# Mixture of experts in 71 steps instead of 72, with the empty steps behind the first experts

### What is the reference?

```python
def _L1_ffn_ref(x, gate_w, rms_w, W1, W2, W3):     # E, K = 8, 2; DM, DE = 128, 352
    y = _rmsnorm(x, rms_w)
    logits = jnp.einsum('bsd,ed->bse', y, gate_w)
    vals, idx = jax.lax.top_k(logits, K)
    w = jax.nn.softmax(vals, axis=-1)
    w_full = jnp.einsum('bsk,bske->bse', w, jax.nn.one_hot(idx, E, dtype=x.dtype))
    up = jnp.einsum('bsd,end->bsen', y, W1)
    gate = jnp.einsum('bsd,end->bsen', y, W2)
    h = jax.nn.silu(up) * gate
    out = jnp.einsum('bsen,emn->bsem', h, W3)
    comb = jnp.einsum('bsem,bse->bsm', out, w_full)
    return x + comb
```

### Which lines change?

The number of steps falls from 72 to 71. The surplus of steps over blocks (extra) is given out one each to the first experts, as one more block behind their last; such a step (after is 1) reads the block of padding and carries the wait for the scatter of the step before. A first block right behind an empty step (keep is 0) loses that wait. The loop over six steps per turn ends at step 60 instead of 66, so that steps 60 to 70 stand as straight code behind it, where steps 66 to 71 did.

```diff
-NPAIR = 72
+NPAIR = 71
...
+            link(dve.memset(after[:], 0.0))
             link(dve.tensor_scalar(cnt2[:], cnt[:], 1.0 / PAIR, None, ALU.mult))
...
             link(dve.tensor_reduce(tiles[:], full[:], AX, ALU.add))
+            link(dve.tensor_reduce(total[:], tiles[:], AX, ALU.add))
+            link(dve.tensor_tensor(extra[:], iota[:, 0:E], total[:].to_broadcast([P, E]), ALU.add))
+            link(dve.tensor_scalar(extra[:], extra[:], float(NPAIR), None, ALU.is_lt))
+            link(dve.tensor_tensor(tiles[:], tiles[:], extra[:], ALU.add))
             link(dve.tensor_tensor_scan(last[:], onesf[:], tiles[:], 0.0, ALU.mult, ALU.add))
             row = lambda a: a[:].unsqueeze(1).to_broadcast([P, NPAIR, E])
+            link(dve.tensor_tensor(ends[:], last[:], extra[:], ALU.mult))
+            link(dve.tensor_tensor(full2[:], row(ends), iota[:, 1:NPAIR + 1].unsqueeze(2).to_broadcast([P, NPAIR, E]), ALU.is_equal))
+            link(dve.tensor_reduce(after[:, 1:NPAIR + 1], full2[:], AX, ALU.add))
+            dve.tensor_tensor(keep[:], after[:, 0:NPAIR], after[:, 1:NPAIR + 1], ALU.is_le)
...
-            dve.tensor_scalar(empty[:], ef[:], float(E), 32.0, ALU.is_ge, ALU.mult)
...
-            link(dve.tensor_scalar(rowf[:], rowf[:], float(E * CAP), None, ALU.min))
-            link(dve.tensor_tensor(firsts[:], firsts[:], empty[:], ALU.max))
+            link(dve.scalar_tensor_tensor(out=rowf[:], in0=after[:, 1:NPAIR + 1], scalar=float(E * CAP), in1=rowf[:], op0=ALU.mult,
+                                          op1=ALU.max))
+            link(dve.tensor_tensor(firsts[:], firsts[:], keep[:], ALU.mult))
+            link(dve.scalar_tensor_tensor(out=firsts[:], in0=after[:, 1:NPAIR + 1], scalar=32.0, in1=firsts[:], op0=ALU.mult, op1=ALU.max))
             link(dve.tensor_tensor(limf[:], firsts[:], turns[:], ALU.add))
...
-            lo, hi = unroll, NPAIR - unroll
+            lo, hi = unroll, unroll * (NPAIR // unroll - 1)
...
             for n in range(3):
-                pool.wait_ge(s_sc[n], 32 * NPAIR // 3)
+                pool.wait_ge(s_sc[n], 32 * len(range(n, NPAIR, 3)))
```

More of the change, by code:

```diff
@@ L1412, in mixer @@
         cmp, full2 = gb("cmp", [P, NPAIR, E]), gb("full2", [P, NPAIR, E])
-        ef, rel, e7, firsts, empty, rowf, limf = (gb(n, [P, NPAIR]) for n in ("ef", "rel", "e7", "firsts", "empty", "rowf", "limf"))
+        ef, rel, e7, firsts, keep, rowf, limf = (gb(n, [P, NPAIR]) for n in ("ef", "rel", "e7", "firsts", "keep", "rowf", "limf"))
+        total, extra, ends, after = gb("total", [P, 1]), gb("extra", [P, E]), gb("ends", [P, E]), gb("after", [P, NPAIR + 1])
         psM = ctx.enter_context(nc.psum_tensor("gt_psM", [P, 4, GT, E], F32))
```

### Where does the old version spend its time?

One profiled execution on the slowest core, in us unless ns is written; L12 is line 12 of the kernel. 1 busy time (PEld: TensorE's weight loads), 2 busy tenths in 40 slices (PEclk: granted clock), 3 DMA queues, 4 the chain that ended last, 5 costly groups with the idle time before them and its releaser, 6 DMA issues. The chain is left out here.

```text
span 1571.7 us, 31366 instructions
## 1 busy us (share of the span) xinstructions
PE 1105.9 (70%) x9304; PEld 724.4 (46%) x9305; DVE 977.3 (62%) x2496; ACT 811.0 (52%) x1797; POOL 846.4 (54%) x911
## 2 busy tenths in 40 slices
PE   1788888888768888849413725566542389999996
PEld 0333333334333333348402614444331278888885
DVE  2788887888768887648574338677754033333332
ACT  0477777777657776701120325656644145545552
POOL 1455555565545555334102533377877367777776
PEclk7799999999989999965555958676755699999998
DMA  4533333333333334146102434112112234444443
GB/s 108 164 89 90 96 90 91 89 90 90 91 82 90 90 96 107 49 151 216 67 0 68 99 78 137 32 46 99 61 53 96 57 52 64 66 64 62 67 64 38
DMA packets 101822, 131.37 MB, mean 84 GB/s; under 512 B 23763, under 2 KB 72723, under 8 KB 98499
## 3 DMA queue, kind: packets, MB, share of 16 engines
q0 software_dynamic: 40608, 44.17, 17.4%
q1 hardware_dynamic: 53042, 72.55, 15.0%
q10 hardware_dynamic: 8032, 12.93, 2.3%
HBM read 65.72 MB, written 63.33 MB: 82 GB/s over the span
## 5 line engine op out<-in xcount | busy, mean ns | idle before, releaser
L551 DVE TENSOR_REDUCE mx<-psS 128x2 f32<-128x768 f32 (+3 forms) x384 | 387.5, 1041 | 120.3 <-PE psS L442 118.9
L622 ACT ACTIVATE probs<-psE 128x512 f32<-128x512 f32 (+2 forms) x768 | 351.5, 523 | 129.0 <-PE psE L456 125.8
L344 POOL TENSOR_SCALAR_AFFINE_SELECT probs<-probs 128x512 f32<-128x512 f32 x256 | 161.5, 641 | 250.8 <-ACT probs L622 250.7
L2095 POOL DMA_INDIRECT out<-ex_y,ex_xg x144 | 224.3, 1557 | 110.2 <-DVE ex_y L2077 82.8
L456 PE MATMUL psE<-qop,kop 63*128 63x512 bf16 (+3 forms) x1024 | 186.5, 307 | 53.9 <-ACT probs L622 28.3
L468 PE MATMUL psY<-probs,vaug 128*32 128x512 f32 (+3 forms) x2048 | 168.2, 447 | 10.0 <-POOL probs L344 10.0
L1493 POOL DMA_INDIRECT expert_tab<-gt_table_rows,gt_idx x128 | 132.4, 1034 | 41.8 <-issue 39.4
L442 PE MATMUL psS<-kop,qop 61*128 61x128 bf16 (+3 forms) x1024 | 140.8, 307 | 0.0
L2077 DVE TENSOR_SCALAR ex_y<-ex_psY,ex_wc 128x128 f32<-128x128 f32 x144 | 43.9, 346 | 153.1 <-DMA out<-ex_y,ex_xg 107.8
L437 PE MATMUL psS<-maskq,spread 64*128 64x128 bf16 (+2 forms) x1536 | 115.2, 225 | 15.4 <-DVE mx L551 15.0
L2026 PE MATMUL ex_psY<-ah_w3s,ex_h 128*128 (+1 forms) x864 | 110.7, 278 | 13.3 <-DVE ex_h L2083 13.3
(11 more groups left out here) (317 smaller groups left out, 2260.6 us busy)
## 6 DMA issues: line engine op xcount, KB each, us to landing
y_scr<-ysb SPq DMA_DIRECT2D x64, 256.0 KB, 2.6
qkv_scr<-parts SPq DMA_DIRECT2D x32, 384.0 KB, 2.6
ex_xg<-expert_tab SPq DMA_DIRECT2D x72, 137.0 KB, 2.1
qop<-qkv_scr POOLq DMA_DIRECT2D x30, 192.0 KB, 4.8
kop<-qkv_scr POOLq DMA_DIRECT2D x30, 192.0 KB, 6.5
pj_num<-y_scr SPq DMA_DIRECT2D x16, 256.0 KB
pj_rec<-rec_scr SPq DMA_DIRECT2D x16, 256.0 KB
x_scr<-x_all ACTq DMA_DIRECT2D x16, 256.0 KB, 3.3
```

The source lines that it names most:

```text
L344: pool.affine_select(diag, diag, [[0, HG], [1, P]], ALU.is_ge, 0.0, base=0, channel_multiplier=-1).then_inc(s_msk, 1)
L551: dve.tensor_reduce(out, src, AX, ALU.max).then_inc(s_su, 1)
L622: act.activation(probs[st % 2][j][:, 2 * p + h0:2 * p + h0 + nh, :].rearrange("p h q -> p (h q)"), ring_bank(st, k)[:, 0:nh * W[j]], ACT.E ...
L2095: pool.indirect_dma_start(out, bass.IndirectOffsetOnAxis(ap=at, axis=0), y[m][:, a], None, compute_op=ALU.add)\
```

### How fast was the old version?

| | |
|---|---|
| median of 3 runs | 1573.73 us (1566.52 to 1575.48) |
| profiled execution | 1573.45 us, span 1571.7 us |
| busy share: PE, DVE, ACT, POOL | 70%, 62%, 52%, 54% |
| granted TensorE clock, whole span | 0.832 |
| granted TensorE clock, 1246 to 1400 us and 1400 to 1541 us | 0.99 and 1.00 |
| L2095, the scatter: 144 indirect DMAs | 224.3 us, 1557 ns each, 1254.8 to 1568.0 us |
| L2077, the scaling: 144 instructions | 43.9 us busy, 153.1 us of idle time before them |

### Faster or slower?

The kernel needs nearly the same time, 0.45% less.

The changed kernel took 1568.19 us (median of 6 runs, 1562.18 to 1569.56), the kernel before 1574.42 us in the runs taken beside it (6 runs, 1566.52 to 1576.55). The ratio is 0.9955, with a 95% interval from 0.9936 to 0.9973; 0.45% of 1574.42 us is 7.1 us; the two medians themselves lie 6.2 us apart. In a second timing (6 runs of the changed kernel beside 29 of the kernel before) the ratio was 0.9949 (0.9931 to 0.9968).

The account below looks back on a forecast made before the run. The prediction took TensorE to set the expert stage's pace (4.15 us per result), except at scatter waits. Removing the 18.38 us tail and adding two steps, 8.30 us, gave 10.1 us less: 1563.6 us, between 1557.0 and 1570.0.

Parts of the forecast that it names:

- The likeliest case: Whole kernel: faster by over 0.5%, chance 0.65, against 0.31 for within 0.5% and 0.04 for slower by over 0.5%.
- the chain of waits at the end: Kernel's end: three empty steps, each waiting for the scatter before; 18.38 us go, two steps at TensorE's pace, 8.30 us, come.
- The waits at expert changes: Expert stage: waits stay seven, after the change two empty steps and five first blocks, so their price cancels.
- the code moved out of the loop: Behind the expert stage's loop: five steps move from the loop into straight code, priced at nothing.
- The end of the kernel: Behind the last result: the scatter stays as it is; the two steps that come take TensorE's pace, 8.30 us.
- the sum: Expert stage: 18.38 us of tail go, two steps of 8.30 us together come, 10.1 us less.
- The lists: Step lists ahead of the expert stage: added VectorE instructions, estimated at 4 us, stand in a gap from 1217.5 to 1246.77.
- The clock: Start of the expert stage: strongest way to a slower end; rising three steps later adds 12.5 us, ending at 1576 us.
- smaller loss: Expert stage: likelier than the clock; an empty step breaks TensorE's run by a full 2 us, twice, leaving 1568 us.

### Why was the prediction right, and where a term was off?

The prediction was 1563.6 us, 10.1 us less than before, and the kernel took 1568.19 us, 7.1 us less by the ratio of 0.9955. That lies in the stated range (1557.0 to 1570.0), and it is faster, as forecast. The likeliest case, faster by over 0.5% (chance 0.65), isn't what the first timing gave as its middle: 0.45% falls under "within 0.5%" (0.31). Its interval (0.27% to 0.64%) and that of the second timing (0.9949, 0.32% to 0.69%) reach beyond 0.5% and to the 0.64% that 10.1 us would be, the first one only just.

**The main cause: the chain of waits at the end.** The prediction said that the kernel ended in three empty steps, each of which waited for the scatter of the step before, and that the 18.4 us of this chain would be replaced by two steps at TensorE's pace, 8.3 us. This is what happened. From the result of step 68 (counted from 0; the last real one before the chain) to the end of the span it was 24.8 us (1546.87 to 1571.7), and from step 68 of the changed kernel, with two real steps to go, it is 14.3 us (1553.14 to 1567.4): 10.6 us less. With the three empty steps moved and the count left at 72 the kernel took 0.9958 of the time before (0.9940 to 0.9977), so the place alone gains; with 71 steps and the empty ones left at the end the trace kept two links of 6.1 us, and the time was 0.9957. These ratios lie too close together to rank the kernels; the traces rank them. From the expert stage's seventh result, the last one ahead of the first expert change, to the end it is 287.7 us before, 281.6 with one step less alone, 280.9 with the place alone and 277.9 with both.

**The waits at expert changes cancel.** The prediction counted seven before (seven first blocks) and seven after (two empty steps and five first blocks) and gave them no price. The traces show seven in both kernels, all but one of them in the changed kernel with 6.0 to 6.3 us between results (the one is the next paragraph's), as before (6.1 to 6.4). That they stay seven rests on the wait being handed over: with the wait also kept on the first block behind an empty step, the first blocks at steps 8 and 18 came 6.1 us behind the empty ones instead of 2.7 and 3.0, and from the seventh result to the end it was 3.5 us longer.

**A term that was mis-sized: the code moved out of the loop, priced at nothing.** It cost about 1 us. The loop ends at step 60 instead of 66. At step 61 an expert change waits for a scatter, and in both traces of the changed kernel this wait made 7.6 us between results instead of 6.0 to 6.3. The scatter landed after 4.7 us instead of 3.3, and in that wait the instruction queues moved two packets. Of the sixteen parts in which the trace records the landing fifteen were in time, by 3.3 us; only the last one came late, 1.1 us behind the end of the larger packet. With the loop run to step 66 and nothing else changed, the packets came later, the step took 6.1 us, and from the seventh result to the end it was 276.9 us instead of 277.9. Before the change the same code came in steps 66 and later, where results kept their 4.15 us. That code reaches an engine in blocks by a DMA queue of its own, at a cost that is "mostly hidden", is what the Trainium skill says in "Runtime: NRT & Kernel Launch", section "Instruction fetch mechanics"; the trace agrees on the queue (instruction queues with packets of 16 and 8 KB), and on hidden where no wait for a scatter lies beneath. The Trainium skill's "DMA: Bandwidth & Descriptors", section "Issuing engines are not separate DMA queues", has it that DMAs run on the same 16 engines and interleave, whichever engine started them; the one late part of sixteen fits that, though the trace does not name the DMA engine of a packet.

**The end of the kernel, off by small amounts that cancel.** The last two results came 3.9 and 2.7 us behind the one before, not 4.15 each, since TensorE has no next step to put in between; GpSimd, with four scatters of 0.30 + 1.56 us each to issue in a row, then ended 7.6 us behind the last result, not 6.45. The two steps and this come to 7.8 us, for 8.3 in the sum.

**The lists.** The extra VectorE instructions for the step lists were estimated at 4 us, off the path. They took 3.1 us, and VectorE still idled 25.35 us behind them: this step held.

**The clock.** The way to a slower end was that TensorE's clock would rise three steps later, for 12.5 us. It didn't: in both kernels it was at full speed from about 5 us ahead of the stage's first result. Another thing came: early in the stage the granted clock fell to its lower level for 3.4 us, in both traces of the changed kernel and in one of two of the kernel before. Behind the stage's third wait for a scatter the fall cost 1.7 us (12.9 instead of 11.2 us from the fourth to the seventh result); beneath that wait, as in the second trace of the changed kernel, nothing.

**A likeness by chance.** The prediction's smaller loss was an empty step that breaks TensorE's run by 2 us, twice, which would end at 1568 us. The time is near that, but this isn't what happened: the two empty steps came 6.2 and 6.3 us behind the step before, as first blocks of an expert do, and the steps behind them 2.7 and 3.0 us later, as behind those.

**Where the rest of the gain went.** From the seventh result to the end, the part that holds all expert changes and the chain, the change gains 9.9 us (287.7 and 287.8 us before, 277.9 and 277.8 after), nearly the forecast. Ahead of it the traces of one and the same kernel differ by more than what is missing: the first seven results span 30.1 and 33.1 us before and 32.9 and 30.9 us after, and the first load of the stage starts between 1238 and 1245 us whatever the kernel. That these parts ran later in the timed runs of the changed kernel isn't shown; nor is it shown that they cost the same on average. Two things are seen to move the start: an instruction packet in the stage's first wait (6.25 us between the first two results without it, 6.6 to 8.0 with it) and the fall of the clock. The 3 us between the forecast and the first timing lie at the edge of what that timing resolves (0.64% against an interval up to 0.64%).

### What carries over to other kernels?

Work that must be there but has no use is cheapest where a wait has to be paid anyway: an empty step put on an existing change-over can take that wait over, while the same steps at the end of the kernel, where nothing is left to run beneath them, pay every wait in full (6.1 us each here for a step of 4.15). Take the wait away from the step behind it, or both are paid. When a change of counts moves the end of a loop, look at what waits in the first steps behind it: the same code, fetched beneath a wait, cost about 1 us here, and nothing six steps later.

### What did the runs show of the hardware?

- **A scatter that lands late behind a fetch of code.** The indirect DMA of 128 rows with accumulation lands in 3.2 to 3.3 us. At step 61, where the instruction queues moved two packets in the same wait, it took 4.7 and 4.8 us in the two traces of the changed kernel; with the loop's end moved by six steps the wait was short again (6.1 us between results instead of 7.6). Late is only one of the landing's sixteen parts, 1.0 to 1.1 us behind the end of a packet of 16 KB that itself takes 0.9 to 1.7 us. The same holds in the stage's first wait, in seven traces of eight; there a packet that came early made the scatter late by 0.3 us only (3.6 us, the first trace of the kernel before), and a later or longer one by 1.1 to 1.8 us. So what the fetch costs depends on where in the wait it falls. That this part waits on one DMA engine behind the packet is what the times suggest; the trace does not name the engine.
- **The clock falls for a moment in the midst of the stage.** The first waits of the stage leave TensorE idle two or three times in a row, and in four of the eight traces the granted clock then falls from 1.00 to 0.50, the lower of its two levels (1.2 instead of 2.4 GHz), for 3.4 us, before it is back at full. In two of the four it fell behind the third wait, after idle times of 1.6 to 1.9 us each, and in the other two already behind the second, after two (0.4 to 1.9 us). The windows of the changed kernel, of its second trace, and of the kernel before in its second trace (stretch, length, busy time of PE, PEld, DVE, ACT and POOL with counts, granted clock, DMA share, GB/s) show its mean over 6 us:

```profile
1276.00:1282.00 6.00, 4.28 (x18) 3.90 (x19) 2.47 (x7) 1.65 (x5) 3.86 (x3) 0.72 0.30 42
```

```profile
1272.00:1278.00 6.00, 5.12 (x22) 4.52 (x23) 1.41 (x5) 2.10 (x5) 3.11 (x2) 0.72 0.35 47
```

```profile
1280.00:1286.00 6.00, 5.87 (x26) 5.25 (x27) 2.21 (x5) 1.97 (x5) 5.00 (x4) 0.72 0.38 47
```

In the first trace of the kernel before, the same stretch (1278 to 1284 us) has a granted clock of 1.00, with idle times of 0.7, 1.7 and 1.8 us ahead of it. Longer idle times alone don't bring the fall: with 71 steps and the empty ones at the end TensorE idled 2.2, 1.8 and 1.7 us, and the clock stayed at 1.00. What decides it isn't shown. Where the clock fell in their midst, the twelve matmuls of one step's ex_psY took 2.33 us instead of 1.60.
